# Products without use on TensorE ahead of the first expert tile and ahead of the second attention's first turning

## What was changed

TensorE's program gets a helper that repeats a product of `ident` with `consts` (128 x 128 by 128 x 256, float32) into PSUM bank 0, whose result nobody reads. Six of them stand ahead of the expert stage of layer 0, behind a wait for the last scatters, and five ahead of the first turning of attention 1, behind a wait for the fetched expert results of the first odd batch row.

```diff
             pe.wait_ge(ld_small, 16 * SMALL_LOADS)
             pe.wait_ge(ones_set, 1)
+
+            def keep_busy(n):
+
+                for k in range(n):
+                    nc.tensor.matmul(ps[:, 0, 0:2 * P], ident[:, :], consts[:, :], start=True, stop=True)
+
+            pe.wait_ge(L0.last_rows_placed, 16 * 2 * 4)
+            keep_busy(6)
             experts(L0)
...
             pe.wait_ge(bias_added, 2)
             keys1(0)
+            pe.wait_ge(yin_loaded[1], 32)
+            keep_busy(5)
             turn_rows1(0, results=False)
             queries1(0)
             pe.wait_ge(c["q_moved"], 1)
```

## The computation

```python
x = x + xattn0(layernorm(x), ctx, ctx)          # 16 heads of 64
# experts 0: 8 experts, top 2
probs = softmax(h @ gate_w.T); topw, sel = top_k(probs, 2); topw /= topw.sum(-1)
gate, up = split(einsum("th,efh->etf", h, gate_up_w))
x = x + sum_e combine[t, e] * ((up * gelu(gate)) @ down_w[e].T)
x = x + xattn1(layernorm(x), ctx, ctx, mask)    # 16 heads of 8, masked
# experts 1: 16 experts, top 1, beside a shared expert
x = x + shared(h) + routed(h)
```

## The kernel as it stood

| what | before |
|---|---|
| median of 3 runs | 1126.5 us (1125.88 to 1129.88) |
| the profiled execution | 1129.91 us |
| its span | 1128.1 us |
| mean granted TensorE clock | 0.941 |
| PE busy | 1006.1 us, 89% |
| DVE / ACT / POOL busy | 622.8 / 517.8 / 574.7 us |

### Its profile

How to read it: one execution, slowest core, us unless ns; L and a number is a source line. 1 busy time by engine, 2 the same in 40 slices (tenths; PEclk the granted TensorE clock), 3 DMA queues, 4 the chain that set the end, 5 groups by cost and what they waited for, 6 DMA issues and landing times.

```text
span 1128.1 us, 25033 instructions
## 1 busy us (share of the span) xinstructions
PE 1006.1 (89%) x7952; PEld 770.6 (68%) x7952; DVE 622.8 (55%) x1395; ACT 517.8 (46%) x1077; POOL 574.7 (51%) x709
## 2 busy tenths in 40 slices
PE   6999999999999995299999993699999997995993
PEld 5677777777777774299999991466666665465862
DVE  4557676757676664222222223799999973831223
ACT  2555555555555552034434431456666664422530
POOL 0222343343425243455555554788888742576656
PEclk9999999999999997599999995799999997997997
DMA  9711123111212123211111110400000000012424
GB/s 328 244 46 46 46 67 88 57 53 53 63 44 63 44 64 102 62 39 47 48 45 49 47 41 26 166 26 28 28 26 26 24 11 15 1 52 71 141 68 119
DMA packets 97744, 73.61 MB, mean 65 GB/s; under 512 B 8288, under 2 KB 92512, under 8 KB 97312
## 3 DMA queue, kind: packets, MB, share of 16 engines
q1 hardware_dynamic: 91552, 60.39, 17.4%
q0 software_dynamic: 6144, 12.60, 3.9%
HBM read 30.49 MB, written 38.27 MB: 61 GB/s over the span
## 4 chain that ended last, share of the span: by engine, by line
PE 70%; POOL 9%; DVE 7%; issue 5%; ACT 4%; DMA 3%; DVEq 1%; SPq 0%; POOLq 0%; ACTq 0%
PE ps L1624 14%; PE ps L1637 7%; PE ps L1428 6%; PE ps L1709 6%; PE ps L1445 5%; PE ps L1456 5%; PE ps L1465 4%; PE ps L1491 4%; PE ps L1433 3%; PE ps L1715 3%; POOL xrows L462 3%; POOL ew L623 3%; PE ps L1697 2%; ACT pT L759 2%; PE ps L1694 1%
## 5 line engine op out<-in xcount | busy, mean ns | idle before, releaser
L416 POOL TENSOR_TENSOR sc<-sc,rinv 128x616 f32<-128x616 f32 x64 | 76.4, 1214 | 223.4 <-DVE rinv L990 223.4
L1235 DVE TENSOR_TENSOR kbd<-ps,qT 128x512 f32<-128x512 f32 (+1 forms) x96 | 60.0, 625 | 213.5 <-PE ps L1624 206.4
L1624 PE MATMUL ps<-qT,rows_all 128*128 128x128 f32 x1344 | 172.3, 281 | 2.3 <-ACT qT L718 1.7
L1624 PEld LDWEIGHTS ps<-qT,rows_all 128*128 128x128 f32 x1344 | 161.4, 196 | 8.0 <-ACT qT L718 6.9
L474 POOL COPY rows_all<-ew 128x1024 f32 (+1 forms) x120 | 92.8, 785 | 111.9 <-PE ps L1624 105.9
L658 ACT COPY pT<-ps 77x512 f32<-77x512 f32 x128 | 71.2, 582 | 116.9 <-PE ps L1456 116.9
L759 ACT COPY pT<-ps 77x512 f32<-77x512 f32 x128 | 71.1, 577 | 46.8 <-PE ps L1709 45.9
L1637 PE MATMUL ps<-rows_all,kbd 128*128 128x128 f32 x672 | 90.9, 275 | 0.1
L526 POOL TENSOR_TENSOR sc<-sc,rinv 128x616 f32<-128x616 f32 x64 | 76.8, 1221 | 24.8 <-DVE rinv L1298 24.7
L1709 PE MATMUL ps<-ident,sc 128*77 128x128 f32 x512 | 81.5, 295 | 7.5 <-POOL sc L526 6.6
L1465 PEld LDWEIGHTS ps<-pT,vv 77*64 77x64 f32 x1024 | 55.2, 139 | 47.6 <-issue 25.5
(11 more groups left out here) (212 smaller groups left out, 1949.3 us busy)
## 6 DMA issues: line engine op xcount, KB each, us to landing
yrows<-zeros SPq DMA_DIRECT2D x16, 1088.0 KB, 5.6
ew<-in_ew SPq DMA_DIRECT2D x1, 6144.0 KB, 18.2
sc<-xrows SPq DMA_DIRECT2D x72, 64.0 KB, 1.8
yrows<-sc SPq DMA_DIRECT2D x72, 64.0 KB, 1.5
rows_all<-xf SPq DMA_DIRECT2D x32, 128.0 KB
xrows<-zeros SPq DMA_DIRECT2D x1, 3072.0 KB, 15.6
ew<-in_ew SPq DMA_DIRECT2D x1, 3072.0 KB, 10.6
sc<-xrows SPq DMA_DIRECT2D x12, 256.0 KB, 2.9
```

The source lines that it names most:

```text
L416: nc.gpsimd.tensor_tensor(p, p, rinv[:, s, k * HALF_HEADS:(k + 1) * HALF_HEADS].unsqueeze(2) .broadcast_to([P, HALF_HEADS, SK]), ALU.mult) ...
L1624: mm = nc.tensor.matmul(ps[:, bank, o:o + P], step_in[:, s, at:at + P], xgT[:, s, k * P:(k + 1) * P], start=True, stop=True)
```

## Timing with the edit

New time over old: 0.9952, so close to no change.

| what | before | after |
|---|---|---|
| median of 7 runs each | 1128.33 us (1125.88 to 1129.88) | 1122.85 us (1120.53 to 1124.98) |
| ratio | | 0.9952, 95% interval 0.9935 to 0.9969 |
| the profiled execution | 1129.91 us | 1120.74 us |
| its span | 1128.1 us | 1119.0 us |
| mean granted clock | 0.941 | 0.948 |

The kernel is faster by 0.48%, 5.5 us between the medians, with 3.5 to 7.3 us inside the interval. The two profiled executions lie further apart than the medians, 9.1 us, so the traces have to be read stretch by stretch.

A forecast was written before the change was run, and what follows sets the result against it. It took the cost to be work at half clock after two idle stretches of TensorE: 1126.5 - 2.9 (layer 0's experts) - 1.2 (attention 1) = 1122.4 us, a gain of 0.36%, range 1119.5 to 1126.0.

The forecast's parts named there:

- 2.9 us saved: Start of layer 0's experts: with the clock up from the start, 5.9 us of half-clock work become about 3.0.
- the clock rose after some 3 us of dense work: Seen in other half-clock stretches; so the last of the six products ahead of the experts should be quicker.
- the six end near 472.2, before the rows land: Ahead of layer 0's experts: six products end near 472.2 us, before the first turning at 472.79.
- the bound of 5.7 us: Ahead of layer 0's experts: six products of 256 columns cost at most six times 0.94 us.
- at most 1.6 us, I count 1.2: Start of attention 1: turning, queries and scores at full clock save at most 1.6 us, counted as 1.2.
- the discount: Attention 1: 1.2 us counted instead of 1.6, because TensorE has gaps there and the clock may fall again.
- The strongest way to slower: Both places: clock doesn't rise, products cost 1.22 us each, work starts 2.1 and 1.4 us late; 1130.0 us; over 0.5% slower: 0.04.

The follow-up runs named there:

- the second profile of the whole change: The whole change run once more, same kernel as after, against the kernel before: 1122.74 us (median of 9), ratio 0.9956.
- the second profile of that kernel: The kernel before, unchanged, timed and profiled against itself: 1127.41 us (median of 12), ratio 0.9994.
- the kernel with the products too early: Against the kernel before: the same eleven products and two waits, but with the products ahead of the waits: 1126.21 us (median of 9), ratio 0.9980.

## Looking back

### Why the prediction was right, and which steps of it missed

The prediction said 1122.4 us, a gain of 0.36%, from two terms: 2.9 us at the start of layer 0's experts and 1.2 us at the start of attention 1. Measured were 1122.85 us and a gain of 0.48% (0.31 to 0.65), 5.5 us. That the two times lie within 0.5 us of each other is luck in part: the forecast was counted down from 1126.5 us, the median of three runs, where seven gave 1128.33; it set out 1.8 us too low and took off 1.4 us too little.

The main cause of the gain is that TensorE's granted clock is up when the first expert tiles come. From the first turning of rows (the first work of TensorE on them) to the third tile's products it took 8.70 us before and 6.20 after; with the six products at this place alone it was 6.09 us and the kernel took 1124.96 us, ratio 0.9966 (0.9949 to 0.9983), more than half of the whole gain. With all eleven products ahead of the waits instead of behind them, so that TensorE idled again before the work, the stretch took 8.66 us: at this place the clock pays, not the instructions.

"2.9 us saved" at the first place was mis-sized; it is 2.50 (2.61 with the six products there alone). Halving 5.9 us takes every record to shrink by half, and they don't: sixteen products behind a wait take 3.78 us at half clock and 2.05 at full, neither the half, 1.89, nor the 1.95 of later tiles that the forecast went by; the second tile's sixteen, through which the clock rose before, go from 2.71 to 2.05; the second turning goes from 0.42 to 0.27. That is 1.73 + 0.66 + 0.15 = 2.54. The first turning saves hardly anything (0.45 to 0.43), for the clock had not risen yet.

The step that failed is the timing of the rise: "the clock rose after some 3 us of dense work", so that the last of the six would be quicker and "the six end near 472.2, before the rows land". In the kernel before two rises did come 3.0 and 3.1 us after TensorE had set to work again (at 735.35 and 721.70), but three others took 5.5 to 7.6 us (711.46 and 1035.72, 964.04); the forecast went by the short ones. In the whole change it rose 6.2 us after the first product, in the run with the first place alone the windows put it near 471.9, 5.0 us after the first, and in the second profile of the whole change 5.2 us after; the work itself, without products, had needed 6.6 us before (472.79 to 479.4), and 5.8 in the second profile of that kernel. The six products ran almost wholly at half clock, 5.46 us (5.29 with this place alone, 5.37 in the second profile of the whole change), within the bound of 5.7 us, and ended just 0.44 us before the first turning. That it was not delayed was luck: the prediction let them start when the first row loads are issued, 5.2 us ahead of the turning, which 5.46 us would have overrun by some 0.3. They started 5.89 us ahead, since their wait ended 0.73 us before the first load was issued.

For attention 1 the forecast was "at most 1.6 us, I count 1.2", since the clock may fall again in TensorE's gaps. Where the clock rose the place saved 1.65 us (5.55 to 3.90 us from the first turning to the first maximum that VectorE takes of the scores), and 1.75 in a second pair of profiles of the two kernels (5.57 to 3.82). With the five products at this place alone the profile showed the clock at 0.5 throughout the opening and 5.55 us. So the size at full clock was near, if a little over the bound, and the discount has another reason than the one given. The clock did fall back in a gap, at 695.6 us in the profile of the change, but behind the first maximum, and at the next one (699.11 against 705.87) the saving was still there. What takes from the place is that 4.6 us of products don't always raise the clock. Eight products begun 2.5 us earlier, 6.28 us long, had it up before they ended; the maximum then came after 3.66 us, 1.89 less than before, and the kernel with this alone took 1125.30 us, ratio 0.9972 (0.9960 to 0.9983), where five products gave 0.9986 (0.9975 to 0.9998). That the clock's rise moves against the start of the work from one execution to the next agrees with the Trainium skill, page TensorE: Matmul & The Clock Gate, Part 1: what watches TensorE's activity runs freely and is not tied to the kernel's start.

The two places sum up to 4.15 us in the first pair of profiles and to 4.0 in the second (2.26 + 1.75), against 4.1 forecast; that the sum fits is luck in part too, since the first term was too large and the second too small. The medians differ by 5.5 and 5.7 us (the second ratio, 0.9956, stands for 5.0). The other 1.0 to 1.7 us lie in stages that the change doesn't touch, and whether they belong to it stays open: the kernel before against itself came out 1.0 us apart (ratio 0.9994, 0.9982 to 1.0005), and the kernel with the products too early, which saved nothing in either place, 2.1 us lower (0.9980, 0.9968 to 0.9991). In the profile of that last kernel 2.2 us of its lead come in between 942.6 and 959.1 us of the kernel before, where the clock was at 0.66 and 0.76 in two stretches of 4 us (944 to 952) that ran at 0.50 before. And the kernel before alone shows such steps: its nine fastest executions (1124.2 to 1126.2 us) are the nine with the highest mean granted clock.

The strongest way to slower, that products would cost 1.22 us each and delay the work by 3.5 us, did not come: they cost 0.91 to 0.93 us each (5.46 / 6, 4.63 / 5). The 1.22 us are those of one product by itself; the first of the six took as long, 1.19 us, and the five behind it 4.27 us together. By its own numbers five such products would have ended at 694.3 us (688.18 + 6.10), not 694.2.

### What to carry to other kernels

Where TensorE idles ahead of dense work that sets the end, products without use behind the last event before that work can bring its clock up, and they are worth at most what the work takes less at full clock, here 2.5 to 2.6 and 1.65 to 1.9 us; put before the idle time instead they saved nothing at either place (8.66 against 8.70 us, 5.52 against 5.55). Make them as long as the rise was seen to take in the traces (5.0 to 6.6 us here), and start them from an event that leaves that much room: five products of 4.63 us raised it in two of three profiles, six and eight of 5.3 to 6.3 us in all four. Before a gain of half a per cent is put down to a change, time the kernel before against itself and compare the stretches one by one: here two profiles of the same kernel were 3.2 us apart.

### What the runs showed of the hardware

How fast TensorE ran 14 us after the start differed between executions, also of identical code: the first turning took 0.44 or 0.69 us, as in other stretches at full and at half clock, and the 32 records behind it 4.5 or 6.7 to 7.1 us. Two of eight profiles had the quick start, and they were about 2.7 us ahead when they reached the rank products (449.5 and 449.6 us against 452.0 to 452.4). The clock column doesn't show it. A window of the kernel before, in which these products ran at the slow pace:

```profile
16.00:17.00 1.00, 1.00 (x6) 0.89 (x5) 0.88 (x7) 0.29 (x1) 0.00 (x0) 1.00 1.07 293
```

It says 1.00, though the turning that runs into this microsecond took 0.69 us. The trace's own list of clock changes explains it: its first entry is a rise, at 21.96 us in this execution, at 21.3 to 21.8 in the other five with the slow start and at 12.9 and 12.5 in the two with the quick one, and the column reads 1.00 for all that lies ahead of the first entry. Near the start of a trace the durations of known products tell the clock better than its column.
